# Scatters of records with at most two under way

### What is the reference?

```python
x = _layernorm(x + attn(x))                      # 32 x 256 tokens, 128 wide
scores = softmax(x @ gate_w + gate_b)            # 8 experts
topk_s, topk_i = top_k(scores, 2)
for i in range(n_exp):
    wi = wf[:, i:i + 1]                          # the token's weight for expert i, or 0
    h = relu(xf * wi @ w1[i] + b1[i])
    y = h @ w2[i] + b2[i]
    out = where(wi > 0, y, out)                  # the last chosen expert wins
x = _layernorm(x + out)
```

### Which lines change?

A batch's scatters signal two semaphores in turn. From the third scatter of a batch on, each waits until the last but one has landed. Who waits for a whole batch now waits for both semaphores.

```diff
-                    eng.wait_ge(scattered[j], 16 * tiles(j))
+                    all_scattered(eng, j)
...
-        scattered = [sem(f"scattered{q}") for q in range(len(BATCHES))]
+
+        scattered = [[sem(f"scattered{q}{turn}") for turn in ("even", "odd")] for q in range(len(BATCHES))]
+
+        def all_scattered(eng, q):
+            for landed in scattered[q]:
+                eng.wait_ge(landed, 16 * tiles(q) // 2)
...
                 for g in range(tiles(q)):
                     pool.wait_ge(ln3_norm[q], g + 1)
+                    if g >= 2:
+                        pool.wait_ge(scattered[q][g % 2], 16 * (g // 2))
                     pool.indirect_dma_start(
                         out=regions,
                         out_offset=bass.IndirectOffsetOnAxis(ap=row_i[:, q, g:g + 1].bitcast(U32), axis=0),
-                        in_=rec[:, ring(q).start + g, :], in_offset=None).then_inc(scattered[q], 16)
+                        in_=rec[:, ring(q).start + g, :], in_offset=None).then_inc(scattered[q][g % 2], 16)
...
-                sp.wait_ge(scattered[q], 16 * tiles(q))
+                all_scattered(sp, q)
```

### What did one profiled run look like?

One profiled execution on the slowest core, in us unless ns is written; L12 is line 12 of the kernel. 1 busy time (PEld: TensorE's weight loads), 2 busy tenths in 40 slices (PEclk: granted clock), 3 DMA queues, 4 the chain that ended last, 5 costly groups with the idle time before them and its releaser, 6 DMA issues.

```text
span 507.8 us, 10868 instructions
## 1 busy us (share of the span) xinstructions
PE 426.6 (84%) x2754; PEld 338.2 (67%) x2754; DVE 377.6 (74%) x1208; ACT 317.9 (63%) x882; POOL 332.2 (65%) x322
## 2 busy tenths in 40 slices
PE   5669999999999978899999985029999999999980
PEld 3236666666666655678777665029999999899880
DVE  4399999999999987646878676706777777777770
ACT  2455666666666662858798877016767766677660
POOL 0145788888888886773177777734666667666662
PEclk9979999999999997999999978559999999999996
DMA  5657655555555443060011111244667766677730
GB/s 152 148 146 166 154 133 134 130 137 125 125 125 125 105 114 93 19 190 1 0 55 54 54 55 55 86 135 141 177 179 192 198 167 183 183 189 188 185 115 2
DMA packets 44667, 62.41 MB, mean 123 GB/s; under 512 B 6702, under 2 KB 30129, under 8 KB 42560
## 3 DMA queue, kind: packets, MB, share of 16 engines
q1 hardware_dynamic: 40000, 52.92, 41.5%
q0 software_dynamic: 4320, 8.47, 4.8%
q10 hardware_dynamic: 288, 0.34, 0.3%
HBM read 48.45 MB, written 13.71 MB: 122 GB/s over the span
## 4 chain that ended last, share of the span: by engine, by line
PE 30%; POOL 25%; issue 20%; DMA 11%; DVE 8%; ACT 2%; POOLq 1%; SPq 1%; ACTq 0%; DVEq 0%
POOL states L1631 12%; PE bank L695 7%; PE bank L679 6%; DMA x_sb<-expert_regions 5%; PE bank L367 4%; DMA out_rows<-x_sb 4%; POOL row_buffers L1616 3%; PE bank L343 3%; POOL x_sb L1644 3%; POOL xn L1622 2%; POOL expert_regions L558 2%; PE bank L959 2%; PE bank L984 2%; PE bank L380 2%; DMA slab<-in_slabs 1%
## 5 line engine op out<-in xcount | busy, mean ns | idle before, releaser
L824 POOL DMA_INDIRECT out_rows<-x_sb x71 | 70.8, 997 | 51.9 <-DVE x_sb L798 21.5
L1631 POOL TENSOR_TENSOR states<-states,queries 128x1024 f32<-128x1024 f32 x32 | 75.5, 2364 | 10.0 <-DVE states L1461 10.0
L695 PE MATMUL bank<-ew,x_sb 128*128 x568 | 79.9, 284 | 0.1
L679 PE MATMUL bank<-x_sb,slab 128*128 128x128 f32 x568 | 78.5, 282 | 1.6 <-DMA slab<-in_slabs 1.1
L558 POOL DMA_INDIRECT expert_regions<-row_buffers,row_i x64 | 62.2, 972 | 19.4 <-issue 16.3
L1461 DVE TENSOR_TENSOR_SCAN states<-bank,kv 128x512 f32<-128x512 f32 x64 | 72.8, 1201 | 0.5 <-issue 0.2
L679 PEld LDWEIGHTS bank<-x_sb,slab 128*128 128x128 f32 x568 | 70.6, 196 | 3.6 <-DMA slab<-in_slabs 1.8
L959 PE MATMUL bank<-states,con 128*128 128x256 f32 x256 | 62.9, 390 | 11.3 <-POOL states L1631 10.1
L695 PEld LDWEIGHTS bank<-ew,x_sb 128*128 128x128 f32 x568 | 69.5, 192 | 3.0 <-issue 0.3
L959 PEld LDWEIGHTS bank<-states,con 128*128 128x128 f32 x256 | 48.2, 193 | 23.3 <-POOL states L1631 14.4
L779 DVE TENSOR_SCALAR x_sb<-bank,slab 128x128 f32<-128x128 f32 x142 | 42.8, 343 | 15.9 <-PE bank L679 15.9
(11 more groups left out here) (186 smaller groups left out, 865.6 us busy)
## 6 DMA issues: line engine op xcount, KB each, us to landing
slab<-in_slabs SPq DMA_DIRECT2D x71, 258.0 KB, 3.2
kv<-values_by_head SPq DMA_DIRECT2D x32, 512.0 KB, 5.8
x_sb<-expert_regions SPq DMA_DIRECT2D x71, 65.0 KB, 2.7
x_sb<-in_x SPq DMA_DIRECT2D x32, 128.0 KB, 6.1
values_by_head<-row_buffers SPq DMA_DIRECT2D x16, 256.0 KB, 2.1
out_rows<-x_sb POOLq DMA_INDIRECT x71
expert_regions<-row_buffers,row_i POOLq DMA_INDIRECT x64, 2.3
expert_regions<-pad_record SPq DMA_DIRECT2D x9, 65.0 KB, 2.4
```

The source lines that it names most:

```text
L679: ins = pe.matmul(bank[2 + 2 * (c // 2) + s][:, (c % 2) * P:(c % 2 + 1) * P], slab[:, q, c * P:(c + 1) * P], c_xwt[:, s, :], start=True, s ...
L695: ins = pe.matmul(bank[6 + s][:, 0:D], c_ht[:, s, c * P:(c + 1) * P], ew2[:, bass.ds(e * HC + c * D, D)], start=(c == 0), stop=(c == HC - 1))
L824: pool.indirect_dma_start(out=out, out_offset=bass.IndirectOffsetOnAxis(ap=rc[:, q, D + 1:REC].bitcast(U32), axis=0), in_=c_y[:, q, :], in ...
L1631: pool.tensor_tensor(half, half, queries[:, s, :].unsqueeze(1).to_broadcast([P, VL, T]), ALU.mult).then_inc(q_applied, 1)
```

### What were the times without the change?

| | before |
|---|---|
| median of 3 runs | 510.84 us (510.27 to 2340.03) |
| profiled execution | 509.55 us |
| its span | 507.8 us |
| GpSimd busy | 332.2 us (65%) |
| scatters of records (L558) | 64, first start 252.3 us, last start 332.8 us |
| scatters, issue to landing, min/median/max | 2.3/2.3/3.8 us |
| share of the chain of waits at L558 | 2% |

### What happened to the run time?

The kernel now needs 3.5% more time.

| | before | after |
|---|---|---|
| median | 510.5 us | 528.16 us (525.63 to 533.25) |
| ratio | | 1.0346, 95% interval 1.0305 to 1.0388 |
| profiled execution | 509.55 us | 528.54 us |
| its span | 507.8 us | 526.4 us |
| first and last start of a scatter | 252.3 and 332.8 us | 250.6 and 350.1 us |

The median of before is the one measured again on the same chip as after; one of its 10 runs took 2340.03 us and one of its 19 runs in the experiments 2060.77 us, and the ratios leave these two out.

A forecast was written before the change was run, and what follows sets the result against it. The prediction took GpSimd's issue of the 64 scatters as the bound: 26 pairs at 0.61 us more gave 16 us, about 527 us; lowered to 13 us for a nop, it forecast 524 us, range 512 to 531 us.

The forecast's parts named there:

- GpSimd's row of scatters bounds the stretch: From 252.3 to 332.8 us GpSimd issues 64 scatters, one every 1.265 us; anything added to that pace moves the end equally.
- just in time: At the scatters: a landing comes 2.29 us after its start, two places are 2.53 us, leaving no room for GpSimd's start.
- The price of a release: GpSimd's start after a wait, taken from expert-stage transfers: 0.85 us, making two scatters 3.14 us in place of 2.53 us.
- upper case: At the scatters: all 26 pairs pay 0.61 us more each, 16 us in all, for about 527 us.
- the nop: The expert stage's wait passes through a nop that scatters lack, so the forecast took 13 us, below 16 us.
- The count of 26 pairs: A batch's first two scatters wait for nothing; 52 of the 64 wait, leaving 26 pairs that pay 0.61 us each.
- The term that was mis-sized most: The scatters' landing, put at 2.29 us after the start in the sum for every waiting pair.
- The strongest way to the other side: At the scatters: waits and decoding run ahead during the previous issue; pace stays 1.265 us, about 511 us; within 2%: 0.38.

### Why was the prediction right, and where its size was off?

The kernel got 3.46% slower, 528.16 us in place of 510.5 us. The cause: the scatters of records set the pace of the stretch that leads to the expert stage, and with at most two under way (from the third of a batch on, each waits until the last but one has landed) a pair of them takes a round trip of 3.04 us in place of 2.53 us. With the new waits alone taken out, the kernel took 512.48 us and the idle time ahead of the scatters fell from 38.4 us to 19.4 us, what it was before; with at most three under way it took 510.21 us; with one, 617.54 us in its single run. The forecast was 524 us, with 512 to 531 us as its range. Its mechanism held; two terms of its sum, which erred in opposite ways, did not measure what they were put at.

- That GpSimd's row of scatters bounds the stretch, so that all that is added to its pace moves the end: held. The 64 scatters kept their 62.2 us of busy time, the idle time ahead of them grew by 19.0 us, and the span by 18.6 us. The chain of waits of the kernel before had the scatters for 2% of the span only; what showed the bound was that no gap between two of them was longer than 0.31 us.
- That a scatter's landing, 2.29 us after its start, is just in time for the next but one at 2.53 us, and that what it leaves no room for is GpSimd's start after the release: held. The wait has to be met 0.73 us ahead of the scatter's start, which is 1.80 us after the start of the scatter that it watches. The landing comes 0.47 us after that.
- The price of a release, 0.85 us, taken from the stores of the expert stage: a little too high. It is 0.77 us from the landing to the start, 0.04 us for the wait and 0.73 us behind it. So a pair takes 3.04 us and not 3.14 us, 0.51 us more than before and not 0.61 us. The forecast took 3 us off its upper case of 16 us, because the wait ahead of those stores passes through a nop. The amount was a guess and came out near: 26 pairs are 2.6 us cheaper than in the upper case. No run shows that the nop is the reason.
- The count of 26 pairs: held. 26 x 0.51 = 13.3 us is the usual pairs' share, next to the 13 us that the forecast settled on. That these two agree is in part luck, as the 13 us rest on that guess.
- The term that was mis-sized most is the landing. The sum took 2.29 us for all of them, although the profile before gave 3.8 us as the longest. Long landings had cost nothing as long as nobody waited for them. With the waits, those for which the next but one has to stand still are paid: five landings of 3.40, 2.71, 3.84, 3.30 and 2.77 us in the chain of the changed kernel are 4.7 us above five of 2.27 us, and of the 19.0 us 5.7 us lie above the usual pairs. Those 4 to 6 us are what the forecast of 524 us lacked.
- The strongest way to the other side, that the sequencer's run ahead hides the waits: it fell for two under way and holds for three. The sequencer does run ahead, but a wait that isn't met 0.73 us before the start delays the start.

The Trainium skill bears on the second point: "DMA: Bandwidth & Descriptors", in its section "Anatomy of one DMA — SWDGE (gpsimd) path", says that a transfer's semaphore wait is done on the issuing sequencer before dispatch and that the DMA engines themselves do not wait on semaphores. The trace agrees: the wait shows on GpSimd's sequencer, 0.73 us ahead of the start. The same section puts the fixed cost of a transfer, most of it the receipt of the last write, at about 2.0 us. The usual landing here, 2.27 us from the start for a tile of records, is of that size.

### What carries over to other kernels?

Before limiting the transfers under way, compare the round trip with the room: landing plus restart against the limit times the pace. Here that is 2.27 + 0.77 = 3.04 us against k x 1.265 us with at most k under way: 1.27, 2.53 and 3.80 us for one, two and three. One cost 107 us, two cost 17.7 us, and three nothing that could be measured. Where the room is short, count with the longest landings of the trace too, since a wait brings to light what the pace had hidden. And a wait's price on a busy engine isn't the time of the wait instruction: the 52 waits with two under way cost 17.7 us, the 61 with three, nearly all met in time, nothing that could be measured.

### What was not expected of the hardware?

- From the end of a met wait to the start of an indirect transfer GpSimd takes 0.73 us, 0.52 us of it in the sequencer, whether it stood for half a microsecond (gap 0.81 us) or longer (gap 2.11 us with one under way). Back to back only 0.30 us show, as the rest lies under the scatter before.
- The landing of the same transfer, 128 records of 520 bytes, took 2.26 to 2.5 us as a rule and up to 4.1 us now and then. In the changed kernel's two windows with its longest ones (3.40 us from 252.0 us, 3.84 us from 289.9 us) the DMA view lists packets of the "instruction" queues beside those of the scatters; in the window of a 2.29 us landing (from 256.2 us) it lists none. In the windows of the landings of 3.30 and 2.77 us (from 326.2 and 330.3 us) it lists packets of the transfers that write the pad records. That any of these is the cause wasn't tested.
